# A graph layer on one core: the edge pass of all engines written out for 208 half groups without loops, TensorE's register loads in another place

### What does this kernel compute?

```python
def reference(x, src, dst, edge_type_4, ...):
    xn = _layernorm(x)
    # _L0_gnn_ref: attention over the edges of each dst (H = 4 heads, C = 64)
    x = x + esum / jnp.maximum(cnt, 1.0)
    q, k, v = (x @ Wq + bq), (x @ Wk + bk), (x @ Wv + bv)
    alpha = jnp.sum(q[dst] * k[src], axis=-1) / jnp.sqrt(jnp.float32(C))
    amax = jax.ops.segment_max(alpha, dst, num_segments=N)
    a = jnp.exp(alpha - amax[dst])
    denom = jax.ops.segment_sum(a, dst, num_segments=N) + 1e-16
    wv = jax.ops.segment_sum(a[:, :, None] * v[src], dst, num_segments=N)
    out = wv / denom[:, :, None]
    ...
    x = x + gnn(xn, ...) + mix(xn, ...)       # mix: linear attention, then fc1, gelu, fc2
    x = x + ffn(_layernorm(x), ...)           # 8 experts of three layers each, weighted
    return x
```

### Which lines change?

The loops over the turns go, for SyncE, GpSimd, ScalarE, TensorE and VectorE alike; each program has its 208 steps (and the lag behind them) written out with numbers known when it is built, so waits are on constants and addresses fixed, apart from the window and place registers, which are still loaded from a table. In TensorE's step the queries of half group i + 2 are spread at the end of step i, where before those of i + 1 were spread at the start of step i, and the loads of the registers of windows and places come after the dense work. The order of the steps of the other engines is as it was.

```diff
--- before.py
+++ after.py
@@ -525,12 +525,7 @@
                         mix_load(m_xn, xnD, NG, 1, "m_xn_in")
                     else:
                         mix_load(m_xn, xnD, g + 1, TG, "m_xn_in")
-            for c in range(U):
-                step(c, c, 0)
-            with sp.Fori(1, TURNS - 1) as it:
-                for c in range(U):
-                    step(it * U + c, c, it)
-            for i in range(U * (TURNS - 1), NHF):
+            for i in range(NHF):
                 step(i, i % U, i // U)
 
 
@@ -757,13 +752,8 @@
                     s = c % KP * HG + g
                     pool.indirect_dma_start(out=kvh(c)[:, g, 0:2 * D], out_offset=None, in_=kvD,
                                             in_offset=bass.IndirectOffsetOnAxis(ap=idx[c // KP][:, s:s + 1], axis=0)).then_inc(sem(f"kv_in{c % KP}"), 16)
-            for c in range(U):
-                gather(c, c, 0)
-            with pool.Fori(1, TURNS) as it:
-                for c in range(U):
-                    gather(it * U + c, c, it)
-            for i in range(U * TURNS, NHF):
-                gather(i, i % U, TURNS)
+            for i in range(NHF):
+                gather(i, i % U, i // U)
 
         @block.scalar
         def _(act):
@@ -888,12 +878,7 @@
                     mix(g, p, 1, 0)
             act.wait_ge(sem("acc_zero"), 1)
             mix_turned(0, TG)
-            for c in range(U):
-                step(c, c, 0)
-            with act.Fori(1, TURNS) as it:
-                for c in range(U):
-                    step(it * U + c, c, it)
-            for i in range(U * TURNS, LAST):
+            for i in range(LAST):
                 step(i, i % U, i // U)
 
 
@@ -1192,15 +1177,13 @@
             def step(i, c, m):
                 known = isinstance(i, int)
                 k = lambda d: m * (U // CH) + (c - d) // CH
-                win = windows_of(i + 1) if not known or i + 1 < NHF else None
-                place = places_of(i - LAG) if not known or 0 <= i - LAG < NHF else None
-                if win:
-                    spread_q(i + 1, c + 1, win)
                 g, p = dense(c, m)
                 if not known or 0 <= g < NG:
                     mix(g, p, TG, 1 if known and g == NG - 1 else TG)
                 elif g == NG:
                     mix(g, p, 1, 0)
+                place = places_of(i - LAG) if not known or 0 <= i - LAG < NHF else None
+                win = windows_of(i + 2) if not known or i + 2 < NHF else None
                 if not known or i > LAG:
                     pe.wait_ge(sem("acc_made"), i - LAG)
                     pe.wait_ge(sem("acc_copied"), i - LAG)
@@ -1232,15 +1215,13 @@
                     pe.transpose(PS_EX, segD[:, :], ident[0:CS * H, 0:CS * H]).then_inc(sem("ex_T"), 1)
                 if not known or 0 <= i - LAG < NHF:
                     gather_up(i - LAG, (c - LAG) % U, place, AC if known and i == LAG else 4)
+                if win:
+                    spread_q(i + 2, c + 2, win)
             pe.wait_ge(sem("acc_zero"), 5)
             spread_q(0, 0, windows_of(0))
             mix_turn(0, TG)
-            for c in range(U):
-                step(c, c, 0)
-            with pe.Fori(1, TURNS) as it:
-                for c in range(U):
-                    step(it * U + c, c, it)
-            for i in range(U * TURNS, LAST):
+            spread_q(1, 1, windows_of(1))
+            for i in range(LAST):
                 step(i, i % U, i // U)
 
 
@@ -1711,12 +1692,7 @@
                     mix(g, p, 1)
             dve.wait_ge(sem("acc_zero"), 4)
             row_one_hots(0, 0, 0)
-            for c in range(U):
-                step(c, c, 0)
-            with dve.Fori(1, TURNS) as it:
-                for c in range(U):
-                    step(it * U + c, c, it)
-            for i in range(U * TURNS, LAST):
+            for i in range(LAST):
                 step(i, i % U, i // U)
             dve.wait_ge(sem("acc_made"), NHF)
             dve.wait_ge(sem("acc_copied"), NHF)
```

### Where does the old version spend its time?

One profiled execution on the slowest core, in us unless ns is written; L12 is line 12 of the kernel. 1 busy time (PEld: TensorE's weight loads), 2 busy tenths in 40 slices (PEclk: granted clock), 3 DMA queues, 4 the chain that ended last, 5 costly groups with the idle time before them and its releaser, 6 DMA issues. The chain is left out here.

```text
span 2996.6 us, 55288 instructions
## 1 busy us (share of the span) xinstructions
PE 2598.2 (87%) x15697; PEld 2175.0 (73%) x15698; DVE 2223.7 (74%) x4394; ACT 1514.7 (51%) x3148; POOL 991.3 (33%) x891
## 2 busy tenths in 40 slices
PE   2286999789888889898888888876999999999999
PEld 1165555467677677677677776756999999999999
DVE  5898222389888988888988988966676777666675
ACT  0021111046555555565555555646666666666665
POOL 0140000276766667666666666720000000000000
PEclk9599999789999999999999999977999999999999
DMA  5120233476666666666666666650000000000000
GB/s 156 31 86 0 88 102 103 148 224 193 200 187 188 193 184 192 187 189 186 193 183 193 190 181 200 189 149 4 15 14 14 14 14 14 14 14 14 14 13 10
DMA packets 189999, 335.95 MB, mean 112 GB/s; under 512 B 31456, under 2 KB 129008, under 8 KB 189766
## 3 DMA queue, kind: packets, MB, share of 16 engines
q0 software_dynamic: 67104, 219.09, 24.7%
q1 hardware_dynamic: 116378, 108.11, 12.0%
q10 hardware_dynamic: 6316, 6.40, 0.8%
HBM read 293.81 MB, written 40.48 MB: 112 GB/s over the span
## 5 line engine op out<-in xcount | busy, mean ns | idle before, releaser
L758 POOL DMA_INDIRECT ring<-kv_rows,idx x832 | 937.3, 1127 | 839.6 <-DMA idx<-src_cols 383.2
L1295 PE MATMUL ps<-f_split,e_up 128*128 128x256 f32 (+1 forms) x3200 | 595.6, 286 | 3.5 <-DVEq L1828 1.3
L934 ACT ACTIVATE f_more<-ps,e_rest 128x256 f32<-128x256 f32 (+1 forms) x800 | 402.3, 553 | 277.9 <-PE ps L1295 276.7
L1295 PEld LDWEIGHTS ps<-f_split,e_up 128*128 128x128 f32 x3200 | 498.3, 192 | 17.4 <-issue 8.0
L1178 PE MATMUL ps<-nodes,ohT 128*128 x1664 | 422.3, 398 | 99.2 <-DVE ring L1608 63.5
L1178 PEld LDWEIGHTS ps<-nodes,ohT 128*128 128x128 f32 x1664 | 318.6, 198 | 186.8 <-issue 142.4
L1295 PE MATMUL ps<-f_split,e_low 128*128 128x256 f32 (+1 forms) x1600 | 453.0, 283 | 0.0
L1189 PE MATMUL ps<-ring 128*128 128x260 f32 x1664 | 445.8, 414 | 0.0
L1798 DVE TENSOR_TENSOR f_split<-f_more,f_split 128x512 fp32r<-128x512 f32 (+1 forms) x400 | 272.7, 682 | 228.7 <-ACT f_split L939 221.8
L1189 PEld LDWEIGHTS ps<-ring 128*128 128x128 f32 x1664 | 317.1, 201 | 43.2
L861 ACT ACTIVATE nodes<-ps 128x780 f32 x208 | 170.8, 821 | 295.2 <-PE ps L1189 266.4
(11 more groups left out here) (308 smaller groups left out, 3486.8 us busy)
## 6 DMA issues: line engine op xcount, KB each, us to landing
relq<-rel_rows SPq DMA_DIRECT2D x208, 128.0 KB, 3.9
ring<-kv_rows,idx POOLq DMA_INDIRECT x832, 4.2
kv_rows<-work SPq DMA_DIRECT2D x49, 256.0 KB, 2.0
xn_rows<-nodes SPq DMA_DIRECT2D x1, 6272.0 KB, 21.7
sx_rows<-work SPq DMA_DIRECT2D x49, 128.0 KB, 1.7
nodes<-in_x_dram ACTq DMA_DIRECT2D x4, 1536.0 KB
work<-in_x_dram SPq DMA_DIRECT2D x48, 128.0 KB, 2.1
m_xn<-xn_rows SPq DMA_DIRECT2D x24, 256.0 KB, 3.4
```

The lines of the kernel that those rows point to most:

```text
L758: pool.indirect_dma_start(out=kvh(c)[:, g, 0:2 * D], out_offset=None, in_=kvD, in_offset=bass.IndirectOffsetOnAxis(ap=idx[c // KP][:, s:s ...
L934: ins = act.activation(f_whole[l][:, m * T2 * P:m * T2 * P + n * P], bank(2 * l + e % 2, m * T2 * P, m * T2 * P + n * P), ACT.Relu, bias=e ...
L1295: last = pe.matmul(bank(2 * l + e % 2, m * T2 * P, m * T2 * P + n * P), e_parts[l][w][:, e, i, m * P:(m + 1) * P], src_[a][:, i * T2 * P:i ...
```

### What were the times without the change?

| | |
|---|---|
| time, median of 3 runs | 2993.37 us (2986.13 to 3002.43) |
| profiled execution: time | 2998.33 us |
| profiled execution: span | 2996.6 us, 55288 instructions |
| PE busy | 2598.2 us (87%) |
| PE weight loads busy | 2175.0 us (73%) |
| DVE busy | 2223.7 us (74%) |
| ACT busy | 1514.7 us (51%) |
| POOL busy | 991.3 us (33%) |
| score products of the pass (L1608), first and last start | 588.4 and 1979.8 us |

### What did the forecast say?

VectorE was taken to set the pass's pace. Between 29 us (turns alone) and 84 us (all 168 looped half groups at the smaller idle time) about 60 was taken: 2993 - 60 = 2933 us, range 2895 to 2975.

### Did it help?

Faster: a run takes 1.6% less time than it did.

The changed kernel takes 2944.12 us (median of 9 runs, 2937.26 to 2955.65) against 2992.73 us (10 runs): ratio 0.9843, 95% interval 0.9824 to 0.9862, 49 us less. The span of the profiled execution falls from 2996.6 to 2946.6 us, by 50.0. The profile is of one execution of each kernel; executions of one kernel differ by more than 10 us (2981 to 3002 us before), so lengths of the pass that are under 10 us apart are told with that in mind. From the first to the last score product of the pass it is 1391.3 us before and 1343.3 after: 48 of those 50 us lie in the pass.

A forecast was written before the change was run, and what follows sets the result against it.

The forecast's parts named there:

- Seven to eight turns at 3.9 us each: In the half-group pass, VectorE's stop at each loop turn, entry and exit included, goes: 27 to 31 us.
- It is VectorE's stop that is on the path: In the pass VectorE sets the pace, busy 144.16 of 165.00 us; its 3.9 us stop each turn is paid.
- Register arithmetic, read from the smaller idle time of the written-out end: VectorE's idle time per looped half group, 0.87 us, could fall to 0.37: 84 us at most, turns included.
- TensorE's loads matter little; its waits on VectorE's `nodes` stay: TensorE's register loads move; idle before L1178, 110.7 us, shrinks partly; L1219's waits on VectorE, 49.2 us, stay.
- The slower end: longer programs that are fetched late, 3029 us: Five longer programs, fetched late, stop the pass 6 us per 24 half groups, plus TensorE's loads: 3029 us; slower 0.05.

### Why was the prediction right, and where its mechanism fell short?

The kernel became 49 us faster, 2944 us, where 2933 us (2895 to 2975) was forecast with a chance of 0.86 for faster. The main cause: at each of the six branches back between the seven bodies of the hardware loop, VectorE stopped for 3.5 to 4.3 us and TensorE beside it for about 3. Around each, three intervals between the starts of VectorE's score product (one for each half group, the pass's step) took 4.5 us more than in the changed kernel. That is 6 * 4.5 = 27 us of the 48 by which the pass from first to last score product became shorter (1391.3 to 1343.3 us). Shorter waits of TensorE for "issue" (nothing that the profile shows) within the bodies gave another 17 between the turns and 4 in the first body, the loop's entry among them.

1. *Seven to eight turns at 3.9 us each, 27 to 31 us on the path.* The sum came out right by two errors that cancel. There are six stops: where the loop is entered and left VectorE waits 0.3 us, and the intervals there lost 1.2 and 0.3 us. Each turn cost more than VectorE's stop, 4.5 us, in part because TensorE's clock fell at four of the six. With bodies of 48 half groups, two turns in place of six, the kernel took 15 us less and the pass 21.3, while a stop stayed at 4.25 us, so the cost goes by the turn and did not grow with this body.

2. *It is VectorE's stop that is on the path.* This step fell short. With VectorE's program alone written out the kernel took 2995 us against 2994: nothing. With all the others written out and VectorE in its loop, it took 2972 us. Around a turn, the three intervals add up to 23.3 us with all loops, 22.0 and 22.1 with one side written out, 18.7 with both; at turns where TensorE kept its full clock the first three are 22.1, 22.0 and 21.4. TensorE stops at its own branch for 3.0 us at the same time, hidden behind VectorE's 3.6. Take either away and the other holds the pass through the semaphores. The rows before said so: TensorE's wait for "issue" ahead of the query matmuls reached 3.4 us, and I read it as register loads only. Of the 20 us that the pass became shorter with only VectorE looped, 12 lie between the turns and 7 at them.

3. *Register arithmetic, read from the smaller idle time of the written-out end.* The sign was right, the term mis-sized and read from VectorE where the time was TensorE's. The forecast took 0.37 us of idle time of VectorE for each half group as the limit (84 us in all). About 60 us were forecast with the turns, 49 came. The changed kernel idles 0.53 us in the middle, and its end runs at 5.99 us per half group as before (6.02), so the end is quick for another reason than being written out; that it has less dense work is the likely one, and no run shows it. Between turns the gain is 2.9 us in 21 half groups. Writing out alone gave 1.9, with the loads in their old place (139.95 us against 141.86), and the new place of the loads alone gave 3.0, with the loops kept (138.90): the two largely take away the same time. TensorE's waits for "issue" ahead of the query matmuls, turns included, were 110.7 us before, 69.0 written out, 79.6 with the new place in loops, 59.4 in the change. It lies in TensorE's program: with VectorE in its loop and the rest written out, that stretch is as quick as with all written out (139.85), with VectorE alone written out it stays at 141.62, and with SyncE, GpSimd and ScalarE looped it is 138.38. That it is register arithmetic is argued; the profile shows only that TensorE waits for "issue".

4. *TensorE's loads matter little; its waits on VectorE's `nodes` stay.* Right for the change: everything written out and the loads left in their old place took 2953 us and gave 1347.8 us of pass, 4.5 more than the change, which the times don't set apart; TensorE's waits on `nodes` are 47.2 us where they were 49.2. With the loops kept, the same edit gained 3 us between turns and lost it at them (2999 us against 2994, ratio 0.9995 to 1.0034), because the query matmuls, put ahead of TensorE's branch, waited out VectorE's stop before TensorE made its own. The two edits are not additive.

5. *The slower end: longer programs that are fetched late, 3029 us.* It did not come. Instruction queues moved 1.85 MB in place of 2.35, and in the pass the written-out programs show no wait of VectorE for "issue". The surplus goes with the loops: queue q8 moved 86 packets before and 74 in every run where TensorE's pass was written out; q14 moved 115 with all looped and 94 with VectorE alone written out.

What a turn waits for is less certain than its cost. In the kernel before, every wait of VectorE for "issue" over 1.5 us within the pass stands at one of the six turns. Two other loops turn without such a stop: one of the preparation with two node tiles in its body ran its 24 turns with no wait over 0.5 us in front of its projection matmuls, and that of the experts, with a body of 75 us and over 600 matmuls (the pass has 720 in 165 us), shows none over 0.3 us. The Trainium skill, "Runtime: NRT & Kernel Launch", section "Instruction fetch mechanics", says that a taken branch to a target outside the pages held forces a fetch of the target before execution goes on; the fall in instruction traffic and the quick turns of the short loop agree. The experts' loop only bounds it: a body can be long and turn without a stop, and no run shows from which length on the stop comes. The Trainium skill, "Advanced Engine Details and Errata", section "Control Flow Timing", has about 108 ns for a compare-and-branch; the stop measured here, 3.9 us for VectorE, is far above it, and the measurement decides for the body of this pass. No run placed a branch with a near target into the pass, so that part stays argued.

With VectorE alone written out, the profiled execution had a pass 10.7 us shorter while the times of ten runs show no gain (ratio 0.9985 to 1.0038). Most of that is TensorE's clock: in the profiled execution of the kernel before, the eight query matmuls behind a turn took 2.8 to 3.8 us at four of the six turns, in this one they ran at full speed at all six. At turns with the full clock the three intervals are 22.1 and 22.0 us, no gain. What is open besides: with SyncE, GpSimd and ScalarE left in loops the pass was 4.9 us shorter than in the change (1338.4 against 1343.3 us) and the time 2941 against 2944 us; the intervals overlap, so no cost of writing out those three is shown.

The waits between 300 and 590 us in the kernel before, for the short loop (L1061 is its projection):

```profile
PEld ps L1061 <- issue: 72.7, 297, 0.5
PEld ps L1052 <- issue: 23.0, 96, 0.3
```

and behind 2060 us, for the experts' loop, where VectorE has no wait for "issue" at all:

```profile
PEld ps L1295 <- issue: 8.0, 24, 0.3
```

### What carries over to other kernels?

A turn of a loop can cost each engine a stop of its own, here 3 to 4 us, and stops that coincide hide each other. Look for it in the waits for "issue" at the turns, on every engine, and count the branches back and not the bodies. If it is there, write out, or lengthen the body of, all engines that hand work to each other in every step (here VectorE and TensorE), since one alone leaves the other's stop on the path (VectorE alone gained nothing, all but VectorE 22 us of the 49); engines with slack can keep their loops (2941 us with three of five looped). If a loop stays, let the engines' branches fall at the same point of the exchange: moving TensorE's matmuls across its branch turned two stops side by side into two in a row. And don't read the pace of an unlooped tail as what the loop's body would reach, unless the tail has the same work.

### What was not expected of the hardware?

A stop can cost more than its length, through TensorE's clock. In the kernel before, TensorE paused 2.7 to 3.0 us at each of the six turns. At two of them the granted clock stayed at 1.00 and the eight query matmuls behind the pause took 1.99 us:

```profile
1230.00:1235.00 5.00, 2.28 (x11) 2.02 (x12) 4.69 (x8) 2.73 (x6) 2.85 (x3) 1.00 0.68 190
```

At the other four they took 2.8 to 3.8 us. At the second turn, for example, VectorE's stop was the shortest of the six (3.47 us), and the clock was 0.56 behind TensorE's pause, near the lower level of 1.2 GHz:

```profile
1067.17 3.57 PE L1178 MATMUL ps<-nodes,ohT 128*128 x8 [2.90 <-issue]
1067.10:1070.90 3.80, 3.73 (x10) 3.05 (x11) 3.30 (x9) 0.82 (x1) 3.19 (x3) 0.56 0.59 174
```

The three intervals around a turn add up to 22.1 us on average at the two turns with the full clock and 23.9 at the other four. An estimate from these: 4 * 1.8 = 7 of the 27 us that the turns cost are the clock's, or less, since VectorE's stops at three of the four were also 0.6 us longer.

With the new place of the loads and the loops kept, all six turns had it. Here is one, after 3.45 us without a matmul:

```profile
1236.00:1239.50 3.50, 0.08 (x1) 0.00 (x0) 1.71 (x3) 2.04 (x6) 1.28 (x2) 1.00 0.52 144
1239.50:1243.00 3.50, 3.47 (x8) 2.33 (x8) 3.33 (x5) 0.69 (x1) 2.89 (x3) 0.54 0.78 182
```

With all but VectorE written out it was two of six, one after 2.66 us of waiting, 3.77 us for the eight, in a stretch with 0.50:

```profile
1227.90:1231.70 3.80, 3.79 (x9) 3.07 (x10) 3.59 (x7) 0.00 (x0) 3.06 (x2) 0.50 0.60 175
```

The length of the pause does not tell the cases apart: after 2.44 us the matmuls took 3.56 us at one turn of that run and 1.99 at another. These rows leave open what does, and a comparison of two single executions can differ by it alone.
